# A recommendation tower on one core: tables split in halves through PSUM, a look-up moved to gathers, the last tiles reordered

### What is the reference?

```python
e = jnp.stack([tbl_0[ids[:, 0]], ..., tbl_25[ids[:, 25]]], axis=1)
all_emb = jnp.concatenate([r_bottom_output[:, None, :], e], axis=1)
gram = jnp.einsum('bfd,bgd->bfg', all_emb, all_emb)
z = gram[:, _TRIU_I, _TRIU_J].reshape(2048, -1)
h = jnp.concatenate([z, r_bottom_output], axis=1)
h = jnp.maximum(h @ W_top1 + b_top1, 0.0)
h = jnp.maximum(h @ W_top2 + b_top2, 0.0)
y = h @ W_top3
```

### What does the change do?

The ids of the first pair are copied to fp32r and spread by fp32r matmuls. All first look-ups use split tables. A table is split in parts of four chunks (21 parts): ScalarE rounds a part into `upper`, then copies the rounded part to the PSUM banks of `gram`, and VectorE subtracts that copy from the table; the first products of pairs wait for all parts. The tenth table is loaded earlier, split ahead of the second tile, and looked up in pairs 1 to 3, so that each tile of pair 4 has one gather more. In the last two tiles layer 2 sums each half of its columns as that half of layer 1 is ready; the bottom products of the last tile, and its transposes of z, come ahead of layer 3 of the tile before.

```diff
-TEN = [1, 2, 3, 4]
+TEN = [1, 2, 3]
...
+    PC = 4
+    PARTS = [(j, c, min(c + PC, NC[j])) for j in [*range(1, NS), 0] for c in range(0, NC[j], PC)]
+    OTHERS = len(PARTS) - 3
...
+        second = gram[0:CH].rearrange("p u (c d) -> p u c d", d=D)
...
+            sp.wait_ge(s_split, split_to(5, K0 - 1))
+            load_table(0)
             load_bottom(0)
             load_ids(1, 0)
-
-            sp.wait_ge(s_split, WHEN[5] + 1)
-            load_table(0)
             load_bottom(1)
             load_ids(1, 1)
...
                     elif (t, g) == (1, 3):
-                        pool.wait_ge(s_ids0p, len(SETS[0]))
+                        pool.wait_ge(s_ids0f, 1)
...
-                                            ident[0:N0, j - 1:j].to_broadcast([N0, CH]), rows_f, start=True, stop=True)
+                                            pick[:, j - 1:j].to_broadcast([N0, CH]), rows_r, start=True, stop=True)
...
-                        if (0, s) in WHOLE:
-                            last = nc.tensor.matmul(dst, whole[j][:, c, :], ones.bitcast(fp32), start=c == 0 and a == 0,
-                                                    stop=c == K0 - 1, skip_group_check=True)
...
-                    if t:
-                        pe.wait_ge(s_z, t)
+
+                    pe.wait_ge(*((s_z, t) if t else (s_split, len(PARTS))))
...
+            def layer2_halves(n, samples):
+
+                dst = take(("h2", n))
+                for u in range(2):
+                    pe.wait_ge(s_h1c, 2 * n + u + 1)
+                    for v in range(C2):
+                        for c in (2 * u, 2 * u + 1):
+                            last = nc.tensor.matmul(dst[:, v * NP:(v + 1) * NP][:, samples], w2s[:, c, v * P:(v + 1) * P],
+                                                    h1[:, c, samples], start=c == 0 and v == 0, stop=c == C1 - 1,
+                                                    skip_group_check=True)
+                last.then_inc(s_h2p, 1)
...
-            layer2(LP, one)
+            layer2_halves(LP, one)
+            layer1_bottom(LP + 1, two)
+            z_transposes(2 * LP + 1)
             layer3(LP, one)
-            z_transposes(2 * LP + 1)
             pe.wait_ge(s_zc, 2 * LP + 2)
-            layer1(LP + 1, 0, LP, two)
-            layer1(LP + 1, 1, LP, two)
-            layer2(LP + 1, two)
+            layer1_z(LP + 1, 0, two)
+            layer1_z(LP + 1, 1, two)
+            layer2_halves(LP + 1, two)
             layer3(LP + 1, two)
...
             def upper_part(j):
+
                 act.wait_ge(s_tab[j], 64 if NC[j] > K0 else 32)
-                copy(upper[:, BASE[j]:BASE[j + 1]], whole[j]).then_inc(s_upper, 1)
+                for n, (k, c0, c1) in enumerate(PARTS):
+                    if k == j:
+                        part = upper[:, BASE[j] + c0:BASE[j] + c1]
+                        copy(part, whole[j][:, c0:c1]).then_inc(s_upper0, 1)
+                        act.wait_ge(s_upper0, n + 1)
+                        if n >= 2:
+                            act.wait_ge(s_split, n - 1)
+                        copy(second[:, n % 2, 0:c1 - c0], part.bitcast(fp32)).then_inc(s_upper, 1)
...
             relu1(LP, 0, one)
             relu1(LP, 1, one)
+            pack(2 * LP + 1)
             relu2(LP, one)
-            pack(2 * LP + 1)
+            copy_z(2 * LP + 1)
             copy_y(LP, one)
-            copy_z(2 * LP + 1)
...
             def split(j):
-                part = slice(BASE[j], BASE[j + 1])
-                dve.wait_ge(s_upper, WHEN[j] + 1)
-                nc.vector.tensor_tensor(lower[:, part], whole[j], upper[:, part].bitcast(fp32),
-                                        ALU.subtract).then_inc(s_split, 1)
+                for n, (k, c0, c1) in enumerate(PARTS):
+                    if k == j:
+                        dve.wait_ge(s_upper, n + 1)
+                        nc.vector.tensor_tensor(lower[:, BASE[j] + c0:BASE[j] + c1], whole[j][:, c0:c1],
+                                                second[:, n % 2, 0:c1 - c0], ALU.subtract).then_inc(s_split, 1)
```

More of the change, by code:

```diff
@@ L51, in dlrm_tower @@
     SETS += [[(0, 1, 2, 3, 4), (5, 6, 7, 8, 9)] if i in TEN else [(1, 2, 3, 4, 5), (6, 7, 8, 9)] for i in range(1, PAIRS)]
-    WHOLE = [(0, 0)]
+    PC = 4
+    PARTS = [(j, c, min(c + PC, NC[j])) for j in [*range(1, NS), 0] for c in range(0, NC[j], PC)]
+    OTHERS = len(PARTS) - 3
     BANK0 = [[0, 1, 2, 0, 1]] + [[0, 0]] * (PAIRS - 1)
@@ L78, in slot @@
     def slot(at):
-        return SW0 * (at % NSLOT0) if at < FIRST else SW * ((at - FIRST) % NSLOT)
+        return SW0 * (at % NSLOT0) if at < FIRST else SW * ((at - FIRST + 2) % NSLOT)
     def used_before(at):
@@ L87, in used_before, with split_to @@
         return max(0, at + 1 - (NSLOT0 if at < FIRST else NSLOT))
+    def split_to(j, c):
+        return next(n for n, (k, a, b) in enumerate(PARTS) if k == j and a <= c < b) + 1
     def banks(i, s):
@@ L103, in dlrm_tower @@
     ORDER += [("t", 2 * LP + 1, 2), ("h2", LP - 1), ("t", 2 * LP + 1, 3), ("z", 2 * LP), ("t", 2 * LP + 1, 4),
-              ("y", LP - 1), ("h1", LP, 0), ("h1", LP, 1), ("h2", LP), ("y", LP), ("z", 2 * LP + 1),
-              ("h1", LP + 1, 0), ("h1", LP + 1, 1), ("h2", LP + 1), ("y", LP + 1)]
+              ("y", LP - 1), ("h1", LP, 0), ("h1", LP, 1), ("h2", LP), ("h1", LP + 1, 0), ("h1", LP + 1, 1),
+              ("y", LP), ("h2", LP + 1), ("y", LP + 1)]
     ctx = ExitStack()
@@ L145, in dlrm_tower @@
         whole += [shared[0:CH, j * K0 * D:(j + 1) * K0 * D].rearrange("p (c d) -> p c d", d=D) for j in range(NS - 1)]
-        WHEN = [NS - 1, *range(NS - 1)]
         gram = ctx.enter_context(nc.psum_tensor("gram", [P, 2, 512], fp32))
         look = ctx.enter_context(nc.psum_tensor("look", [P, 3, 512], fp32))
+        second = gram[0:CH].rearrange("p u (c d) -> p u c d", d=D)
         ring = [ctx.enter_context(nc.psum_tensor(f"ring{b}", [P, 512], fp32)) for b in range(RB)]
@@ L163, in dlrm_tower @@
         s_tab = [sem(f"table_loaded{j}") for j in range(NS)]
-        s_upper = sem("upper_parts")
-        s_split = sem("tables_split")
+        s_upper0 = sem("upper_parts_rounded")
+        s_upper = sem("upper_parts_copied")
+        s_split = sem("parts_split")
         s_bT = [sem(f"bottom_loaded{k}") for k in range(2)]
@@ L188, in bank @@
         def bank(name):
+            if name == ("z", 2 * LP + 1):
+                return look[:, 0, :]
             return ring[ORDER.index(name) % RB]
@@ L207, in dlrm_tower @@
         rows_i = e[0:N0, 1, NT - 4:NT - 2, :].rearrange("p c d -> p (c d)").bitcast(i32)
-        rows_f = e[0:N0, 1, NT - 2:NT, :].rearrange("p c d -> p (c d)")
+        rows_r = upper[0:N0, 2:4, :].rearrange("p c d -> p (c d)")
+        pick = upper[0:N0, 0, 0:N0]
         block = ctx.enter_context(nc.Block())
@@ L245, in _ @@
                 load_table(j)
+            sp.wait_ge(s_split, split_to(5, K0 - 1))
+            load_table(0)
             load_bottom(0)
             load_ids(1, 0)
-            sp.wait_ge(s_split, WHEN[5] + 1)
-            load_table(0)
             load_bottom(1)
             load_ids(1, 1)
-            sp.wait_ge(s_ohfree, chunks_to(0, 0))
-            sp.wait_ge(s_split, NS - 1)
+            sp.wait_ge(s_split, OTHERS)
             sp.dma_start(w1zs[:], w1z.rearrange("m p n -> p m n")).then_inc(s_w, 16)
@@ L298, in take @@
             def take(name):
-                n = ORDER.index(name)
+                n = ORDER.index(name) if name in ORDER else 0
                 if n >= RB:
@@ L311, in look_up @@
                         pe.wait_ge(s_lc, banks_to(*SEQ[n - 1]))
-                    if c == 0 and s == 0 and i in (1, TEN[0]):
-                        pe.wait_ge(s_split, NS if js[0] == 0 else NS - 1)
+                    if c == 0 and s == 0 and i == 1:
+                        pe.wait_ge(s_split, len(PARTS))
                     pe.wait_ge(s_oh, first + c + 1)
@@ L341, in look_up_first @@
                 for a, j in enumerate(js):
-                    if (0, s) in WHOLE:
-                        pe.wait_ge(s_tab[j], 32)
-                    else:
-                        pe.wait_ge(s_split, WHEN[j] + 1)
                     dst = look[:, BANK0[0][s], a * NP:(a + 1) * NP]
                     for c in range(K0):
+                        if c % PC == 0:
+                            pe.wait_ge(s_split, split_to(j, c))
                         pe.wait_ge(s_oh, first + c + 1)
                         ones = oh[:, slot(first + c) + a, 0:NP]
-                        if (0, s) in WHOLE:
-                            last = nc.tensor.matmul(dst, whole[j][:, c, :], ones.bitcast(fp32), start=c == 0 and a == 0,
-                                                    stop=c == K0 - 1, skip_group_check=True)
[L353 to L357, removed]
+                        nc.tensor.matmul(dst, upper[:, BASE[j] + c, :], ones, start=c == 0 and a == 0,
+                                         stop=False, skip_group_check=True)
```

(44 more changed lines are left out.)

### What does the profiler show before the change?

How to read it: one execution, slowest core, us unless ns; L and a number is a source line. 1 busy time by engine, 2 the same in 40 slices (tenths; PEclk the granted TensorE clock), 3 DMA queues, 4 the chain that set the end, 5 groups by cost and what they waited for, 6 DMA issues and landing times.

```text
span 370.9 us, 13530 instructions
## 1 busy us (share of the span) xinstructions
PE 348.1 (94%) x6234; PEld 313.6 (85%) x6234; DVE 224.9 (61%) x189; ACT 127.8 (34%) x243; POOL 259.8 (70%) x272
## 2 busy tenths in 40 slices
PE   7977598799999999999999999999999999999985
PEld 5777498698899989898998979898999989897875
DVE  5388579791769717893568809774677838630120
ACT  3535402433224421534305431344314421543422
POOL 5788777777777777777777777777777777777000
PEclk9999989999999999999999999999999999999999
DMA  7966753212424133231423224141424242222000
GB/s 202 261 158 189 205 149 123 59 51 58 139 55 127 50 105 93 57 123 51 145 53 107 73 72 126 51 130 53 143 54 115 65 137 61 52 58 51 11 4 0
DMA packets 15735, 35.40 MB, mean 95 GB/s; under 512 B 6110, under 2 KB 7908, under 8 KB 15680
## 3 DMA queue, kind: packets, MB, share of 16 engines
q0 software_dynamic: 8448, 17.32, 17.7%
q1 hardware_dynamic: 7232, 17.23, 15.5%
HBM read 34.52 MB, written 0.01 MB: 93 GB/s over the span
## 4 chain that ended last, share of the span: by engine, by line
PE 73%; POOL 14%; issue 5%; ACT 3%; DMA 3%; DVE 1%; SPq 0%; ACTq 0%
PE look L320 18%; PE look L322 15%; POOL e L291 14%; PE gram L382 11%; PE ring L404 10%; PE ring L415 8%; PE ring L366 5%; PE ring L402 4%; DMA e<-table,idx 2%; ACT shared L615 2%; PE ring L391 1%; PE ring L426 1%; DVE oh L716 1%; DMA idx<-ids 1%; DVE shared L729 1%
## 5 line engine op out<-in xcount | busy, mean ns | idle before, releaser
L291 POOL DMA_INDIRECT e<-table,idx x264 | 259.0, 981 | 82.1 <-issue 77.7
L716 DVE TENSOR_SCALAR oh<-ids_b,row_of 125x1280 fp32r<-125x1280 int32 (+2 forms) x160 | 183.9, 1205 | 32.5 <-PE look L322 21.0
L320 PE MATMUL look<-oh,upper 125*128 125x256 f32 x544 | 142.9, 299 | 5.8 <-DVE oh L716 4.3
L322 PE MATMUL look<-oh,lower 125*128 125x256 f32 x544 | 134.0, 282 | 0.0
L320 PEld LDWEIGHTS look<-oh,upper 125*128 125x128 f32 x544 | 103.1, 189 | 8.2 <-issue 4.1
L322 PEld LDWEIGHTS look<-oh,lower 125*128 125x128 f32 x544 | 103.4, 190 | 0.0
L729 DVE STREAM_TRANSPOSE shared<-gram 128x864 f32<-128x864 f32 x16 | 30.8, 1924 | 91.8 <-PE gram L382 91.8
L583 ACT COPY eT<-ring 128x384 f32<-128x384 f32 (+2 forms) x80 | 47.4, 608 | 79.0 <-PE ring L366 79.0
L382 PEld LDWEIGHTS gram<-eT 128*32 128x32 f32 x4096 | 44.8, 110 | 15.8 <-issue 8.6
L382 PE MATMUL gram<-eT 128*32 128x27 f32 x4096 | 53.5, 196 | 1.7 <-issue 0.8
L404 PE MATMUL ring<-shared 126*128 126x256 f32 (+1 forms) x216 | 47.5, 355 | 0.0
(11 more groups left out here) (30 smaller groups left out, 139.0 us busy)
## 6 DMA issues: line engine op xcount, KB each, us to landing
ids_b<-ids_small SPq DMA_DIRECT2D x14, 640.0 KB, 4.7
shared<-table SPq DMA_DIRECT2D x10, 448.0 KB
e<-table,idx POOLq DMA_INDIRECT x264
bT<-bottom_t SPq DMA_DIRECT2D x8, 128.0 KB
shared<-w1z SPq DMA_DIRECT2D x1, 756.0 KB
shared<-table SPq DMA_DIRECT2D x10, 52.0 KB
shared<-w SPq DMA_DIRECT2D x1, 512.0 KB
shared<-w1r SPq DMA_DIRECT2D x1, 256.0 KB
```

Of the source, the lines that this page charges most:

```text
L291: nc.gpsimd.indirect_dma_start(out=e[:, t % 2, s, :], out_offset=None, in_=tables[s], in_offset=bass.IndirectOffsetOnAxis(ap=idx[:, t, s:s ...
L320: nc.tensor.matmul(dst, upper[:, BASE[j] + c, :], ones, start=c == 0 and a % 2 == 0, stop=False, skip_group_check=True)
L322: last = nc.tensor.matmul(dst, lower[:, BASE[j] + c, :], ones, start=False, stop=c == NC[j] - 1, skip_group_check=True)
L716: nc.vector.tensor_scalar(oh[:, slot(at):slot(at) + w, 0:NP], ids_at(i, s, w)[0:CH], row_of[:, c:c + 1], None, ALU.is_equal).then_inc(s_oh, 1)
```

### How fast was the old version?

| what | before |
| --- | --- |
| median of 3 runs | 374.98 us (372.34 to 375.77) |
| profiled execution | 372.69 us, span 370.9 us |
| TensorE matmuls busy | 348.1 us, 94% of the span |
| VectorE busy | 224.9 us, 61% |
| ScalarE busy | 127.8 us, 34% |
| GpSimd: 264 gathers | 259.0 us, and 77.7 us of issue between them |
| last gather | starts at 341.81 us, takes 0.94 us |
| last transposes of gathered rows | start at 347.83 us |

### What did the forecast say?

From about 46 us TensorE hardly waits, with GpSimd's gathers nearly as full. Opening 4, pair 4 2.1 and tail 3.5, less 1 given back, make 8.6 us off 375: about 366.5 us, range 362.5 to 371.5.

### Faster or slower?

Faster: a run takes 3.0% less time than it did.

The changed kernel takes 362.84 us (median of four runs, 362.61 to 363.62), against 373.66 us for the kernel before (372.08 to 375.77) beside it: a ratio of 0.970, with a 95% interval of 0.965 to 0.975. The spans of the profiled executions are 370.9 and 360.7 us, a difference of 10.2 us.

The account below looks back on a forecast made before the run.

Parts of the forecast that it names:

- the opening: Before the second pair: copies and other work on ScalarE let the first pair end near 42 us, not 46.4; 4 us won.
- The gathers' stalls: GpSimd's gathers in the opening: with one subtraction operand in PSUM, their stalls shrink by about 6 us.
- stalls that merely stay: Case for GpSimd's gathers: if the stalls stay, the last gathers come late and the time is about 371 us.
- the rival with 380 us: Opening: ScalarE's doubled copies take over 2 us a part, first pair ends near 57 us; 380 us; slower by over 1%: 0.05.
- The tenth table: Pair 4 on TensorE: 20 matmuls of 0.12 us go, two transposes come; 2.1 us less.
- GpSimd's two further gathers: Pair 4: GpSimd gets 2.5 us more, which shorter stalls must pay for; may give back 1 us at the end.
- The end: Tail, last two tiles: layer 2 by halves, bottom products and layer 3 moved; 3.5 us won.
- layer 2 by halves in the tile before the last: Tail: about half of layer 2's 2.04 us lies under the second ReLU, in both last tiles; 1 us each.

### Why was the prediction right or wrong?

The prediction had the sign and the places of the gain, but too little of it: 8.5 us (375 to 366.5) where the two kernels, run side by side, differ by 10.8 us (373.66 to 362.84); the time is at the low edge of the range. The step that failed is the size of the opening: 4 us were put down for it, and the traces show 6.1 us.

**The main cause** is the shorter opening, and it needs two things at once, since two trains run side by side there: GpSimd's gathers, and the opening on TensorE and ScalarE. With both undone in the changed kernel, it took 369.01 us, 6.2 us of the 10.8, of which some may be the clock's (granted 0.66 from 50 to 60 us, against 1.00 with the fp32 work alone back). With only the subtraction's second operand back in SBUF it took 366.57 us (3.7 us), with only the fp32 spread and first look-up back 367.76 us (4.9 us); the sum, 8.6 us, is more than both together, because the later train hides much of the other's delay. The rest is the tenth table, 1.9 us (364.73 us with it looked up in four pairs; 1.3 us by the trace, where the rest stands ahead of those look-ups, with a granted clock of 0.50 from 65.71 to 69.12 us against 1.00), and the end, 2.4 us (365.23 us with the old order): 6.2 + 1.9 + 2.4 = 10.5 us. Fastest execution against fastest, the three are 5.1, 1.4 and 2.6 us of 9.5 us.

The traces say the same from the other side, by the time at which VectorE starts on the products of tile 4: 138.00 us in the kernel before, 131.93 us in the changed one, 6.1 us ahead. With the operand back in SBUF 2.4 us of this lead are left (135.56 us), with the fp32 work back 0.8 us (137.18 us). The earlier load of the tenth table, also a part of the new opening, was not undone by itself; it is still in place in both runs, and with the fp32 work back it and the early gathers together give no more than these 0.8 us.

- **The gathers' stalls, forecast to shrink by about 6 us: right in kind, 7.4 us.** Gathers that had taken 4.59 and 3.21 us while VectorE subtracted two SBUF operands are at 1.28 us at most; over the 0.944 us of an undisturbed gather, the sum fell from 9.8 to 2.4 us, and rose to 7.4 us when the operand alone went back to SBUF. The Trainium skill, page "SBUF — State Buffer", section "Who interferes with whom", says that a VectorE instruction with two SBUF inputs contends with a GpSimd instruction that reads SBUF; this pair of runs agrees, with 7.4 against 2.4 us. For stalls that merely stay, the forecast had late last gathers and 371 us, 4.5 us more than its 366.5; the run with the operand back cost 3.7 us, and by another path, as 3.6 us of it stand at tile 4.
- **The opening, sized at 4 us: too small; this is the step that failed most.** It was 6.1 us at tile 4. The forecast put the end of the first pair, and with it the first chunk of the second pair's look-up, near 42 us, by ScalarE's work alone: 26 us of copies and 8 us of other work from 7.5 us on. Measured, the copies began at 6.5 us (1.0 us earlier) and took 1.17 us a part, 24.6 us for 21 parts (1.4 us less), and the chunk came at 39.69 us against 46.39 us. The freed gathers stood in the forecast without a gain of their own in the opening; stalled again, they cost 3.6 us at tile 4. The worry that each part might take over 2 us, tied to its own rounding and to the subtraction two parts back, was the rival with 380 us: ScalarE waited 0.25 us for a subtraction once.
- **Why 6.7 us at that chunk were 4.2 us at tile 0.** In the changed kernel TensorE stands for 2.20 us until 47.05 us; no wait explains it. At tile 4 the lead is back at 6.07 us: in between, TensorE in the kernel before stood 0.81 us until 66.52 us, without a wait that shows, and 0.91 us for gathers until 97.34 us. The changed one has neither.
- **The tenth table, sized at 2.1 us: near.** From tile 6 to tile 8 it is 2.5 us. The forecast that GpSimd's two further gathers may take 1 us back at the end is wrong in its cause: TensorE's list of waits has none for a gather after 40 us, and the last gather leaves GpSimd at 337.94 us, 2.55 us ahead of its transposes. Yet 1.2 us are given back between tiles 8 and 14, also with the table alone changed. TensorE ran the same matmuls there but for one transpose, and its pair products were busy 20.1 us in place of 19.4 us, layer 3 1.6 us in place of 1.3 us; what slows them wasn't found.
- **The end, sized at 3.5 us (its terms, 1 + 1 + 0.9 + 0.7, make 3.6): too large.** The trace shows 2.8 us from the last first-layer product on, and the old order costs 2.4 us. The term that was wrong is layer 2 by halves in the tile before the last: 1 us was forecast, 0.2 us came, because the last pair products had filled the ReLU's time already. In the last tile, with nothing to fill it, 0.94 us came.

### What carries over to other kernels?

Where two engines' trains run side by side through an opening, compare the gain of each with the lead of the other: shortening one alone stops paying when the other becomes the later one, and undoing either costs most of the whole (3.7 and 4.9 of 6.2 us). An engine can be slowed by another engine's choice of memory, so look at single long instructions (4.59 us among 0.94 us), not at the mean (981 against 953 ns). Before a wait is counted as a gain, see what work already stands in it.

### What did the runs show of the hardware?

- ScalarE's busy time rose by 12.5 us, and yet the kernel got shorter: with a copy to PSUM of 0.59 us for each part, GpSimd's stalls are 2.4 us. With the operand back in SBUF and all copies still made, they are 7.4 us, and the kernel took 3.7 us more.
- The subtractions take 0.69 us a part with either place of the operand; a gather beside three of them in a row took 2.38 us with both operands in SBUF, and 0.94 us with one operand in PSUM. VectorE's one-hots have one SBUF tensor as input, and yet a gather beside four of 512 columns takes 1.26 us, beside those of 1,280 columns 0.94 us. The narrow ones are also the faster, 1.2 columns a ns (4 x 512 in 1.67 us) against 0.87 (5 x 1,280 in 7.35 us). From the timelines of VectorE and GpSimd in the changed kernel:

```profile
11.31 2.07 DVE L766 TENSOR_TENSOR lower<-shared,gram 125x512 fp32r<-125x512 f32 x3
...
14.48 1.67 DVE L759 TENSOR_SCALAR oh<-ids_b,row_of 125x512 fp32r<-125x512 int32 x4
...
38.00 7.35 DVE L759 TENSOR_SCALAR oh<-ids_b,row_of 125x1280 fp32r<-125x1280 int32 x5
```

```profile
12.11 0.94 POOL L301 DMA_INDIRECT e<-table,idx  x1 [0.30 <-issue]
...
14.61 1.26 POOL L301 DMA_INDIRECT e<-table,idx  x1 [0.30 <-issue]
...
38.58 0.94 POOL L301 DMA_INDIRECT e<-table,idx  x1 [0.30 <-issue]
```

- The pause of TensorE behind the first products of tile 0 is there in the changed kernel and in all five runs (2.20, 3.21, 1.66, 1.71, 2.85 and 2.46 us), at different times. It falls where weights still arrive: from 40 to 50 us the DMA engines of the changed kernel are 0.87 busy. The Trainium skill, page "Runtime: NRT & Kernel Launch", section "Instruction fetch mechanics", says that the sequencer fetches instructions by a DMA queue of its own while it runs; the traces have such packets, of 16 KB. In all six runs the pause ends 1.3 to 1.5 us after one of them has ended (45.66 and 47.05 us in the changed kernel), and in the four whose TensorE program is the same up to there it stands ahead of the same matmul. This fits a late fetch; that it is one was not tried.
